# Rewriting the chains behind a four-layer graph network's messages, and giving every engine a new order

## The edit

1. Small operations: square roots of x and the artanh go through Ln and Exp on ScalarE (`exp(-0.5 ln x)`) in most places in place of eight VectorE operations each; the artanh's series has fewer terms; operations no longer each wait for the one before them, but for the one whose result they read. ScalarE's tables are loaded by name.
2. x and h of both groups stay on chip (`b_x`, `b_h`), and are no longer stored and loaded again; the normalisations use bn_stats and one Relu.
3. The planned times are all new. The main steps of the first stage keep their order, now in units (0 to 64). Group 0's `lead` and `pair` are planned inside it, attention sets start at 66.8, and group 1's `lead` and `pair` and group 0's `mix` are planned between attention sets.

```diff
-    ("lead", 0, "pe"): (152.9, 154.8, 157.8, 259.5, 268.9, 270.8),
-    ("pair", 0, "pe"): (287.0, 288.8, 290.1, 291.8, 293.9),
-    ("mix", 0, "pe"): (347.1, 415.0, 419.4, 421.9, 424.7),
-    ("last", 0, "pe"): (453.9, 455.8, 462.0, 463.8, 465.9, 468.0, 470.1),
-    ("last", 1, "pe"): (522.0, 523.8, 529.8, 531.6, 533.8, 535.9, 538.0),
-SETS_AT = (322.2, 334.6, 349.4, 361.8, 373.4, 384.0, 394.0, 404.0, 418.8, 430.5)
+    ("lead", 0, "pe"): (36.05, 44.05, 45.2, 46.2, 47.05, 48.05),
+    ("pair", 0, "pe"): (53.2, 56.2, 56.65, 57.2, 58.2),
+    ("lead", 1, "pe"): (69.07, 70.58, 72.54, 77.9, 79.7, 82.42),
+    ("pair", 1, "pe"): (96.05, 98.1, 99.76, 103.47, 107.35),
+    ("mix", 0, "pe"): (111.23, 145.06, 146.86, 149.58, 153.57),
+    ("last", 0, "pe"): (183.89, 186.71, 195.16, 197.51, 200.06, 202.61, 205.21),
+    ("mix", 1, "pe"): (207.83, 218.97, 220.49, 222.63, 225.87),
+    ("last", 1, "pe"): (246.84, 248.96, 254.82, 256.35, 258.8, 261.25, 263.85),
+ATTENTION_AT = {
+    "inputs": (66.8, 69.58, 74.83,
...
+        185.39, 188.32, 194.04),
...
# SyncE: x and h no longer travel
-            SP.dma_start(d["x1"][:, nodes, :], bX[g][:]).then_inc(d_x1, 16)
-            SP.dma_start(d["h"][:, nodes, :], bH[:, 0:SIZES[g]]).then_inc(d_h, 16)
-            SP.dma_start(aH[:, 0:SIZES[g]], d["h"][:, nodes, :]).then_inc(d_adj, 16)
-            SP.dma_start(fXs[g % 2][:, 0:SIZES[g]], d["x1"][:, nodes, :]).then_inc(d_fx, 16)
...
# ScalarE, mix
-            squares_of(fSQ, fUU, sF("n1")).then_inc(f["usq"], 1)
+            table("natural_log_exp_and_others")
+            A.wait_ge(f["usq"], g + 1)
+            A.activation(sF("ld", 2), sF("deg", 2), ACT.Ln).then_inc(*own.gives())
+            own.before(A)
+            A.activation(sF("rdeg", 2), sF("ld", 2), ACT.Exp, scale=-0.5).then_inc(f["uinv"], 1)
...
# VectorE, mix (a stretch of it)
-            yield from rsqrt(sF("in2"), sF("n2"), sF("sq"))
-            tt(sF("sn2"), sF("n2"), sF("in2"), MU)
...
-            yield from series(sF("o"), sF("q"))
-            yield
-            V.wait_ge(f["ln"], g + 1)
-            stt(sF("w"), sF("w"), 0.5, sF("zr"), MU, MU)
-            yield
-            yield from blend(sF("o"), sF("w"), sF("q"))
+            V.wait_ge(f["ninv"], g + 1)
+            large = ts(sF("zc"), sF("sn2"), MAX_NORM, MI, SMALL, MA, gives=(f["zc"], g))
...
+            series = ts(sF("o"), sF("q"), 1.0 / 7, MU, 1.0 / 5, AD, after=square)
+            series = tt(sF("o"), sF("o"), sF("q"), MU, after=series)
+            stt(sF("o"), sF("o"), 1.0 / 3, sF("q"), AD, MU, after=series)
+            yield
+            V.wait_ge(f["lz"], g + 1)
+            tt(sF("w"), sF("lp"), sF("lm"), SU)
+            stt(sF("w"), sF("w"), 0.5, sF("rz"), MU, MU)
+            slope = stt(sF("w"), sF("o"), FROM_SMALL, sF("w"), AD, AD)
```

More of the change, by code:

```diff
@@ L147, in between @@
-def between(knots, x):
-    k = int(min(max(x // 1, 0), len(knots) - 2))
-    return knots[k] + (x - k) * (knots[k + 1] - knots[k])
[8 rows of a table added]
+    ("lead", 0, "act"): (36.55, 44.55, 46.55, 47.5, 48.5, 49.5, 50.5, 52.05),
+    ("pair", 0, "act"): (56.5, 57.333, 57.667, 58.5, 59.5, 60.5),
+    ("lead", 1, "act"): (69.92, 70.59, 78.86, 81.47, 83.06, 86.99, 90.79, 91.93),
+    ("pair", 1, "act"): (97.0, 99.32, 101.64, 105.22, 109.1, 114.31),
+    ("mix", 0, "act"): (112.72, 146.01, 148.63, 152.47, 158.0, 161.92, 163.06, 167.07, 170.88, 175.15),
@@ new lines @@
+    ("last", 0, "act"): (179.01, 182.92, 185.87, 191.29, 193.93, 196.84, 199.05, 201.6),
+    ("mix", 1, "act"): (208.7, 219.82, 221.96, 223.92, 229.13, 230.73, 232.62, 234.63, 237.08, 242.0),
+    ("last", 1, "act"): (243.75, 245.86, 248.29, 253.23, 253.86, 255.68, 257.79, 260.24),
+    ("mix", 0, "dve"): (5.25, 142.1, 157.35, 158.11, 160.15, 162.14, 164.87, 168.68, 172.18, 175.36),
+    ("lead", 0, "dve"): (46.167, 46.333, 47.25, 48.125, 48.25, 48.375, 50.25, 51.25, 53.25),
+    ("pair", 0, "dve"): (54.167, 54.333, 57.25, 58.25, 59.167, 59.333, 60.25, 61.25),
@@ new lines @@
+    ("lead", 1, "dve"): (74.73, 75.46, 77.9, 82.14, 83.32, 84.78, 88.59, 91.01, 93.64),
+    ("pair", 1, "dve"): (96.05, 96.24, 102.43, 105.66, 109.54, 109.97, 113.74, 117.34),
+    ("mix", 1, "dve"): (176.54, 216.03, 228.47, 229.23, 231.27, 232.23, 234.43, 235.51, 239.03, 242.22),
+    ("last", 0, "dve"): (178.05, 180.72, 188.49, 189.66, 191.72, 199.49, 202.04, 204.06, 206.68),
+    ("last", 1, "dve"): (243.39, 245.46, 250.43, 251.6, 253.66, 258.23, 260.68, 262.7, 265.32),
+    ("pair", 0, "gp"): (60.8, 62.8, 63.31, 63.32),
@@ L152, in at @@
+    ("mix", 0, "gp"): (63.33,),
+    ("pair", 1, "gp"): (102.43, 113.02, 119.21, 119.93),
+    ("last", 0, "gp"): (183.89,),
+    ("mix", 1, "gp"): (185.04,),
+    ("last", 1, "gp"): (246.84,),
+    ("mix", 0, "sp"): (2.0, 135.21, 137.68, 140.56),
+    ("pair", 0, "sp"): (48.01, 58.59, 59.31, 62.21),
+    ("pair", 1, "sp"): (110.09, 122.29, 123.01, 125.91),
+    ("mix", 1, "sp"): (147.76, 208.19, 211.61, 214.49),
+    ("last", 0, "sp"): (207.83,),
+    ("last", 1, "sp"): (266.47,),
+}
 def at(step, n):
-    lagged = n + LAGS[step]
@@ L154, in at @@
-    if step in ("inputs", "silu", "dots", "outer", "weights"):
-        return between(SETS_AT, lagged / 4)
-    return between(TILE_AT, lagged / PARTS)
+    return n + LAGS[step] if step in LAGS else ATTENTION_AT[step][n]
 class Order:
@@ L172, in gives, with before @@
         return sem, 1
-    def before(self, engine):
-        if self.last is not None:
-            engine.wait_ge(*self.last)
+    def before(self, engine, mark=True):
+        if mark is True:
+            mark = self.last
+        if mark:
+            engine.wait_ge(*mark)
 class Paced:
@@ L1070, in act_program, with table @@
     def act_program():
+        own, loaded = Order(o_act), [None]
+        def table(name):
+            if loaded[0] != name:
+                A.preload_act_table_set(name)
+                loaded[0] = name
         def squares(tile, n):
@@ L1082, in softplus @@
         def softplus(n):
+            table("softplus")
             A.wait_ge(s_pre, n + 1)
@@ L1087, in silu @@
         def silu(p):
+            table("silu_and_others")
             A.wait_ge(s_pair, p // 2 + 1)
@@ L1287, in ops, with ts @@
         def ops(own):
-            def ts(o, i, s1, op0, s2=None, op1=None, gives=()):
-                own.before(V)
+            def ts(o, i, s1, op0, s2=None, op1=None, gives=(), after=True):
+                own.before(V, after)
                 if op1 is None:
@@ L1307, in rsum @@
[L1307 to L1324 removed]
+                return own.last
@@ new lines, in tt, with stt, recip @@
+            def tt(o, x, y, op, gives=(), after=True):
+                own.before(V, after)
+                V.tensor_tensor(o, x, y, op).then_inc(*own.gives(*gives))
+                return own.last
+            def stt(o, x, s, y, op0, op1, gives=(), after=True):
+                own.before(V, after)
+                V.scalar_tensor_tensor(o, x, s, y, op0, op1).then_inc(*own.gives(*gives))
+                return own.last
+            def recip(o, i, gives=(), after=True):
+                own.before(V, after)
+                V.reciprocal(o, i).then_inc(*own.gives(*gives))
+                return own.last
@@ new lines, in rsum, with dots_of @@
+            def rsum(o, i, gives=(), after=True):
+                own.before(V, after)
+                V.tensor_reduce(o, i, AX, ALU.add).then_inc(*own.gives(*gives))
+                return own.last
+            def dots_of(junk, x, scalar, y, op0, sums, after=True):
+                own.before(V, after)
+                for k in range(sums.shape[1]):
+                    end = V.scalar_tensor_tensor(junk[:, k, :], x[:, k, :], scalar, y[:, k, :], op0, ALU.mult, accum_out=sums[:, k:k + 1])
+                end.then_inc(*own.gives())
+                return own.last
@@ L1326, in rsqrt, with moments @@
+            def moments(st, mv, x, gt, after=True):
+                own.before(V, after)
+                for k in range(gt):
+                    end = V.bn_stats(st[:, k, :], x[:, k, :])
+                end.then_inc(*own.gives())
+                own.before(V)
+                for k in range(gt):
+                    end = V.bn_aggr(mv[:, k, :], st[:, k, :])
+                end.then_inc(*own.gives())
+                return own.last
             def rsqrt(o, x, sq):
                 ts(o.bitcast(I32), x.bitcast(I32), -0.5, ALU.mult, MAGIC, ALU.add)
-                yield BETWEEN
@@ L1357, in lead @@
             yield
             taken(V, num["y"])
-            rsum(sB("mean"), bX[g][:, 0:gt])
-            yield BETWEEN
-            ts(sB("mean"), sB("mean"), 1.0 / P, MU)
+            known = moments(bST, bMV, X, gt)
+            before(V, d_hw, g * 64)
+            own.before(V, known)
+            for k in range(gt):
+                end = V.tensor_scalar(XC[:, k, :], X[:, k, :], bMV[:, k, 0:1], None, SU)
+            end.then_inc(*own.gives(b["xc"], g))
+            centred = own.last
```

(183 more changed lines are left out.)

733 lines of the change are left out of this document (214 added, 519 removed), and 4 rows, old and new, of the table ATTENTION_AT.

## The computation

```python
# layer 0: 64*64 pairs of nodes a graph; Gaussian basis, two filters, a sum over neighbours
g = exp(coeff * (e[..., None] - offsets)**2)          # 64 offsets
Wf = (softplus(g @ W1.T + b1) - LN2) @ W2.T + b2
y = einsum('bjf,bijf->bif', r @ Wa.T, Wf * A * A)     # then softplus, Wd2
# layer 1: hyperbolic attention, again over all pairs of nodes
h = proj(mobius_add(proj(mobius_matvec(W, x)), hyp_bias))   # norms, artanh, tanh
x_loc = logmap(h_i, h_j)                              # root and artanh for each pair
att = sigmoid(silu([0, x_loc] @ att_w1.T + b) @ att_w2.T + b2)
s = sum_j(att * x_loc * mask);  s = silu([0, s] @ mlp_w1.T + b1) @ mlp_w2.T + b2
out = proj(expmap(s, h));  out = proj(expmap0(silu(logmap0(out))))
# layer 2: adjacency scaled by 1/sqrt(degree) on both sides, times x, times W
# layer 3: mean over incoming edges of x @ W_s, plus x @ W_r, then W_upd
```

## The kernel as it stood

| | before |
|---|---|
| median of 3 runs | 629.6 us (629.03 to 633.39) |
| profiled execution | 630.47 us, span of the slowest core 628.7 us |
| busy: TensorE / VectorE / ScalarE / GpSimd | 405.2 / 250.1 / 307.0 / 95.4 us |
| HBM read, written | 29.95 MB, 4.46 MB |

### Its profile

One profiled execution on the slowest core, in us unless ns is written; L12 is line 12 of the kernel. 1 busy time (PEld: TensorE's weight loads), 2 busy tenths in 40 slices (PEclk: granted clock), 3 DMA queues, 4 the chain that ended last, 5 costly groups with the idle time before them and its releaser, 6 DMA issues.

```text
span 628.7 us, 10271 instructions; the slowest of 8 cores (623.1 to 628.7 us)
## 1 busy us (share of the span) xinstructions
PE 405.2 (64%) x4006; PEld 272.1 (43%) x4006; DVE 250.1 (40%) x774; ACT 307.0 (49%) x374; POOL 95.4 (15%) x190
## 2 busy tenths in 40 slices
PE   0748999999999999995263089637686004442035
PEld 0435776767766776674132055324343003321023
DVE  3311373433323434445778625700002763115541
ACT  2649296949485959333233158745674222011310
POOL 3200110110100010100021235322320021000110
PEclk9976999999999999998555569786999555555555
DMA  5680606060606060000121646455641010110000
GB/s 98 129 179 1 134 3 134 2 135 2 134 1 134 1 152 2 3 1 0 51 67 32 96 77 143 61 83 67 101 59 37 1 33 0 37 39 1 0 1 17
DMA packets 42880, 35.34 MB, mean 56 GB/s; under 512 B 14544, under 2 KB 40528, under 8 KB 41936
## 3 DMA queue, kind: packets, MB, share of 16 engines
q1 hardware_dynamic: 42832, 34.69, 28.5%
HBM read 29.95 MB, written 4.46 MB: 55 GB/s over the span
## 4 chain that ended last, share of the span: by engine, by line
PE 48%; DVE 16%; SPq 10%; ACT 9%; DMA 7%; issue 6%; POOL 3%; DVEq 0%; POOLq 0%; ACTq 0%
PE PS L817 18%; PE PS L803 9%; PE PS L833 5%; PE PS L889 3%; PE PS L857 3%; SPq L499 3%; DMA f_gauss<-in_adj 2%; POOL f_gauss L707 2%; PE PS L903 2%; DVE f_small L1297 2%; DMA att_d<-a_att 2%; SPq L565 1%; SPq L598 1%; SPq L505 1%; PE PS L875 1%
## 5 line engine op out<-in xcount | busy, mean ns | idle before, releaser
L1798 DVE TENSOR_TENSOR f_prod<-PS,f_r 128x512 f32<-128x512 f32 x128 | 88.3, 691 | 150.3 <-PE PS L817 150.3
L817 PEld LDWEIGHTS PS<-w_W2T,f_h 128*128 128x128 f32 x1024 | 122.9, 197 | 48.9 <-issue 42.8
L817 PE MATMUL PS<-w_W2T,f_h 128*128 128x128 f32 x1024 | 135.1, 287 | 0.0
L1085 ACT ACTIVATE f_h<-PS,c_b 128x1024 f32<-128x1024 f32 x64 | 70.5, 1111 | 64.2 <-PE PS L803 63.9
L1092 ACT ACTIVATE f_h<-PS,c_att_b 128x1024 f32<-128x1024 f32 x64 | 68.2, 1111 | 51.9 <-PE PS L857 51.9
L803 PE MATMUL PS<-f_gauss,W1two 64*128 64x512 f32 x256 | 76.3, 675 | 12.6 <-ACT f_h L1085 12.1
L857 PE MATMUL PS<-f_gauss,a_rows 32*128 32x128 f32 x1024 | 44.3, 315 | 53.1 <-DMA a_rows<-hw_d 40.0
L857 PEld LDWEIGHTS PS<-f_gauss,a_rows 32*128 32x128 f32 x1024 | 37.9, 215 | 81.6 <-issue 42.7
L707 POOL TENSOR_TENSOR f_gauss<-a_by_i,a_by_j 128x256 f32<-128x256 f32 x64 | 38.9, 634 | 73.6 <-PE PS L857 53.3
L889 PE MATMUL PS<-f_abt,f_gauss 128*128 128x128 f32 x16 | 4.1, 441 | 62.1 <-DVE f_gauss L1301 62.1
L833 PE MATMUL PS<-f_prod,f_a 128*32 128x128 f32 x1024 | 41.4, 280 | 0.2 <-DVE f_prod L1798 0.2
(11 more groups left out here) (252 smaller groups left out, 432.5 us busy)
## 6 DMA issues: line engine op xcount, KB each, us to landing
f_gauss<-in_adj SPq DMA_DIRECT2D x14, 1024.0 KB, 10.9
a_rows<-hw_d SPq DMA_DIRECT2D x128, 64.0 KB
f_gauss<-in_adj SPq DMA_DIRECT2D x8, 256.0 KB, 9.7
hw_d<-b_xc SPq DMA_DIRECT2D x4, 256.0 KB, 2.6
hw_d<-b_sq SPq DMA_DIRECT2D x4, 256.0 KB, 3.3
b_x<-in_x SPq DMA_DIRECT2D x2, 256.0 KB, 10.2
x_d<-b_x SPq DMA_DIRECT2D x2, 256.0 KB, 7.0
h_d<-b_h SPq DMA_DIRECT2D x2, 256.0 KB, 3.7
```

The costliest lines, as they stand in the source:

```text
L817: last = PE.matmul(post(graph)[:, k, :], H[n % H_BUFS][:, graph, k * P:(k + 1) * P], W["W2T"][:], start=True, stop=True)
L1085: A.activation(H[n % H_BUFS][:], pre(n), ACT.Softplus, bias=cols["b1"][:]).then_inc(s_ssp, 1)
L1798: V.tensor_tensor(PR[n % PR_BUFS][:, graph], post(graph), R2[:, tile, graph, :].unsqueeze(1).broadcast_to([P, BLOCKS_A_UNIT, P]), MU).then ...
```

## Forecast, written ahead of the run

Behind the first stage only dependence was taken to bound the kernel; 303 us to the first stage's end, 140 for the sets and 77 behind them gave 520, with collisions 523 us, between 498 and 550.

## Timing with the edit

Faster: a run takes 13.9% less time than it did.

The changed kernel takes 543.4 us (median of four runs, 541.11 to 551.04), against 629.7 us for the kernel before on the same chip; the ratio is 0.861, with an interval of 0.855 to 0.866.

The account below looks back on a forecast made before the run.

Parts of the forecast that it names:

- Behind the first stage nothing bounds the kernel but dependence: Four stretches behind the first stage: chains run alone, TensorE busy 22 of 61, 65 of 105, 39 of 89, 25 of 85 us.
- First stage to 303 us, attention from there: Group 0's lead and pair move into the first stage, ending near 303 instead of 289 us; attention starts there, not at 350.
- Sets 140 us: Attention sets, with group 1's lead and pair and group 0's mix between them: 140 us instead of 105, until 443 us.
- One chain of 77 us behind the sets: Behind the sets: group 0's chain goes mostly under them; group 1's stays, 77 us after some 45 small operations go.
- a few for collisions: Interleaved middle of the kernel: a few us added for collisions, taking the sum from 520 to 523 us.
- The fear that an in-order engine would meet a step too early: Both stages: others stand behind the early step, overlap is lost, 680 us; chance 0.02 for slower by over 1%.

## Review

### Why the time came out near the forecast, and where the steps missed

**The main cause is the order.** With the new operations in the order of before the kernel took 605.0 us; with the old operations in the new order 581.7 us; with both 543.4 us, against 629.7. The operations are worth 25 us alone, the order 48 us alone, and 62 us once the operations are there (605.0 less 543.4). The 62 us divide into two steps. With group 0's lead and pair under the first stage and group 1's between the attention sets, but both groups' mix and last still behind them, the kernel took 569.2 us, 36 less than 605.0; group 0's mix and last under the sets brought the other 26. Undoing the first move alone, group 0's lead and pair behind the first stage again, costs 53 us (596.3 us), more than the 36: in the order of before group 1's lead and pair ran beside group 0's in the same stretch (68.8 us with both groups' chains in it, 66.0 with group 0's alone), and between the sets they cost 16.

**Behind the first stage nothing bounds the kernel but dependence, so work moved from there under another stage is worth nearly its whole length.** Right for the first move: the stretch between first stage and sets fell from 66.0 to 9.7 us, and the first stage paid 4.9. Half right for the second: 46 us left the end, but 20 of them came back in the sets. What a stage paid was near the TensorE time that the moved work added to it, in both cases: TensorE was busy for 5.1 us more in the first stage, which grew by 4.9, and for 16.6 us more in the sets, which grew by 19.8. How much idle time a stage had does not explain the difference, as TensorE was busy for 98% of the first stage (234 of 239 us) and 72% of the sets (85 of 118.5 us). In the sets TensorE ended with more idle time than before, 42.8 against 33.0 us, so the new work did not fill its waits.

**First stage to 303 us, attention from there.** The stage ended at 292.9 us, and the first set began 9.7 us later, at about 302.6. The start was right and its parts were not: TensorE's share of the moved chains was priced at 11 us and more, and the stage grew by 5.8 us over the kernel before. What took the rest was the gap before the first set, which the forecast had at nothing: SyncE still had twenty loads of rows to issue when the factor U, which the first set needs, was ready, and stored it 12 us later (core 3). That the two errors cancelled to 0.4 us is luck.

**Sets 140 us, "the 32 sets took 105 us".** This is the step that failed. The 105 us were a window from 350 to 455 us, which closed where the chain of waits turns to group 0's weights; on that core the first set began at 363 us and the last dot products ran until 481.5, and the sets took 117 us (median). What the forecast added for the chains between them, 35 us, is what was measured (117.3 to 152.9), and in the parts that it named: 26 us of TensorE's work and 10 of waits. The sets ended near 455.5 us and not at 443.

**One chain of 77 us behind the sets, from two of 89 and 85.** One chain was left, and it took 80.2 us. But the two had never stood behind the sets in full: with group 0's first 26 us beside the last sets, 147 us stood there, not 174. Fewer operations took 12 us from each chain (147.2 to 122.6 for two, with the new operations alone in the old order); the forecast had 8. It also started too low: one chain of old operations alone behind the sets took 92.4 us in the new order, not 85, and 92.4 less 12.2 is the 80.2 measured.

**The sum.** 303, 140 and 77 with a few for collisions gave 523 us; 302.6, 152.9 and 80.2 are 535.7, about the median span (535.3), and the slowest core adds some microseconds. The miss of 20 us is the sets' 13, the chain's 3 and 8 between the median span and the time, less the 3 that the forecast had for collisions.

**The fear that an in-order engine would meet a step too early** came true in small. In the changed kernel group 1's sets waited 7.4 us for factors that SyncE had queued behind sixteen loads. With the old, longer chains in the same order TensorE stood 12.2 us at one step, and the sets took 178.1 us. In the old order the new operations left the sets as they were (117.3 and 116.7 us), in the new one they shorten them by 25: that is where the two halves of the change give more together than apart. That short chains keep their place in a plan with little slack is the likely reason; a plan made for the long ones was not tried.

**What keeping x and h on chip gave by itself wasn't tried.** The change as a whole moves 33.24 MB in place of 35.34, by the pages of the slowest cores.

### What to carry to other kernels

Where the engines in order stand idle through chains of small operations, look first for a stage to put whole chains under: here putting group 0's first chains back behind the first stage cost 53 us while they cost that stage 5, and shortening every chain was worth 25. As the price of such a move expect at least the TensorE time of the moved work, even under a stage where TensorE has idle time left: under the attention sets 17 of the 20 us that came back were that. Take a stage's length from the first and last instruction of its own kind on the engine, not from where the critical path turns to something else, and plan the DMA queue as an engine with an order of its own: loads issued ahead of one store that was ready stood ahead of waits of TensorE of 10 and 7 us here. How much of these a better queue order would save was not tried.

### What the runs showed of the hardware that I had not expected

ScalarE loaded tables 68 times against 46 before, 87 us of its time, and a change is only the load. Timeline of the kernel after, core 3:

```profile
332.26 1.11 ACT L1056 ACTIVATE f_h<-PS,c_att_b 128x1024 f32<-128x1024 f32 x1
333.38 1.28 ACT L1029 ACT_TABLE_LOAD   x1
334.68 0.21 ACT L1106 ACTIVATE b_small<-b_small 128x4 f32<-128x4 f32 x1
```

The load begins 0.01 us after the Silu and the next activation 0.02 us after the load by these rows, 1.31 us for the whole switch; on this core each of the 68 loads but the first, which waited for a DMA, begins within 0.02 us of the end of the operation before it. The Trainium skill ("ScalarE: Activation LUTs", What ACT_TABLE_LOAD costs) states about 1283 ns for the load, which agrees, and a drain of about 1380 ns on top, 2.66 us for a switch, of which nothing is seen here; the measurement decides.

In the last chain a VectorE operation on 128x4 numbers took 160 to 180 ns, and a product of two tiles of 128x256 about 425. By these two, 252 more elements a row cost some 260 ns, so of the 160 ns some 4 depend on the size (an estimate), and leaving out operations shortens such a chain where smaller tiles would not. The Trainium skill ("VectorE: DVE Perf Modes", The TRN2 errata) says that operations reading SBUF pay a fixed extra latency for each instruction. The two durations show a fixed part, which agrees; that it is extra, no run here shows.

TensorE's granted clock was 0.98 in the first stage, 0.83 in the sets and 0.55 in the 80 us behind them, where TensorE was busy for 29.5 us: the matmuls of the last chain ran for the most part at 1.2 GHz, the lower of its two levels.
